# Gradient sweep of an audio tower: the bias add moved from TensorE to ScalarE, and the prologue ordered per engine

### Which function is being tuned?

```python
h = _L0_tok_ref(x, blur)                       # max of 2 rows, 3 taps, stride 2
xn = _layernorm(h)
keys, values = xn @ Wk, xn @ Wv
alr = sigmoid(xn @ Wlr + blr) * 0.1
def _lmm(Ws, bs, x):
    for i in range(2):
        x = x + silu(x @ Ws[i] + bs[i])
    return x
gWs, gbs = grad(sum(mean((_lmm(Ws, bs, keys) - values) ** 2, -1) * alr))
nWs, nbs = adamw_step(Ws, gWs), adamw_step(bs, gbs)
h = h + _lmm(nWs, nbs, xn @ Wq)
h = h + _L0_ffn_ref(_layernorm(h))             # 8 experts, three layers each
```

### What was edited?

The bias of both layers is no longer added by matmuls. Once, a matmul spreads the biases over 125 partitions and VectorE copies them to `bias_rows`; in each step ScalarE writes them into the bank, and the first matmul of the layer accumulates onto them. So that the bank accumulates everywhere, the turns that use these banks now cover the whole bank (128 columns per turn, sources of 128 partitions). The prologue is written out for each engine: the first six rows come first, each weight has its own semaphore, taps and small inputs go through ScalarE's queue (the three taps as one request), VectorE blurs the first pair itself, and the turn of `wq` moves behind the loop. The optimiser uses a tile of its own (`scratch`) for its temporary values in place of `raw_q`.

```diff
 sync:
-                load_rows(0, 0)
-                sp.dma_start(raw_k[:, :, :], wk.rearrange("(k p) n -> p k n", p=128)).then_inc(kw_loaded, 16)
-                for l in range(2):
-                    sp.dma_start(raw_w[:, l], ws[l].rearrange("(k p) n -> p k n", p=128)).then_inc(kw_loaded, 16)
-                for c in range(3):
-                    for a in range(2):
-                        sp.dma_start(blur_w[:, c, a, :], blur[c].broadcast_to([TOK, D])).then_inc(taps_loaded, 16)
...
+                sp.dma_start(rows[:, 0:6, :].rearrange("p r d -> p (r d)"), first_rows[:, 0:6 * D]).then_inc(first_loaded, 16)
+                load_weights(raw_k[:, :, :], wk, k_loaded)
+                load_weights(raw_w[:, 0], ws[0], w0_loaded)
+                sp.dma_start(rows[:, 6:10, :].rearrange("p r d -> p (r d)"),
+                             first_rows[:, 6 * D:10 * D]).then_inc(x_loaded[0], 16)
+                load_weights(raw_v[:, :, :], wv, v_loaded)
+                load_weights(raw_w[:, 1], ws[1], w1_loaded)
+                load_rows(0, 1)
+                load_weights(raw_q[:, :, :], wq, q_loaded)
+                load_rows(0, 2)
 scalar:
+                act.dma_start(blur_w[:, 0:3, :].rearrange("p c d -> p (c d)"),
+                              blur.rearrange("c o d -> o (c d)").broadcast_to([TOK, 3 * D])).then_inc(taps_loaded, 16)
...
+        def write_bias(bank, l):
+            return nc.scalar.copy(pair(bank), bias_rows[:, l].broadcast_to([TOK, 2, D]))
...
                     if s.has(CUR):
+                        if s.has(BACK):
+                            act.wait_ge(dz1t_ready, s.n(BACK))
+                        else:
+                            act.wait_ge(weights_turned, Z1_OPEN)
+                        write_bias(p_z1, 1).then_inc(b1_written, 1)
...
+                    if s.has(CUR) and s.has(NORM):
+                        act.wait_ge(x1t_ready, s.n(CUR))
+                        write_bias(p_z0, 0).then_inc(b0_written, 1)
...
-                gradient_steps(act, step)
+                setup_first()
+                step(Step(0, NORM))
+                act.wait_ge(setup_v, B_COPIED)
+                write_bias(p_z0, 0).then_inc(b0_written, 1)
+                setup_rest()
+                gradient_steps(act, step, 0)
 vector:
+                def first_taps():
+                    h = hbuf[:, 0:2, :]
+                    dve.wait_ge(taps_loaded, 16)
+                    dve.wait_ge(pooled, 1)
+                    for c, out in ((0, h), (1, tap1[:, :, :]), (2, tap2[:, :, :])):
+                        nc.vector.tensor_tensor(out, pool[:, c:c + 3:2, :], blur_w[:, c:c + 1, :].broadcast_to([TOK, 2, D]),
+                                                ALU.mult).then_inc(tok_ops, 1)
...
+                def start():
+                    nc.vector.memset(x1[:, :, :, :], 0.0)
+                    nc.vector.memset(dz1[:, :, :], 0.0).then_inc(setup_v, 1)
+                    pool_rows(Step(0, AHEAD))
...
+                    first_taps()
+                    statistics(Step(0, STAT))
+                    pool_rows(Step(0, AHEAD + 1))
...
+                    nc.vector.tensor_copy(bias_rows[:, :, 0, :], pair(p_z0)).then_inc(setup_v, 1)
...
+                start()
+                gradient_steps(dve, step, 0)
 tensor:
-                        if l is not None:
-                            last = mm(out, bias_on[:, :], bias[:, l, :], start=False, stop=True, skip_group_check=True)
...
-                        layer(p_z0, xt, w_z, 0).then_inc(z0_filled, 1)
+                        pe.wait_ge(b0_written, s.n(CUR))
+                        layer(p_z0, xt, w_z, start=False).then_inc(z0_filled, 1)
                         layer(p_k, xt, w_k).then_inc(k_filled, 1)
...
-                        transposes(p_z1, dz1).then_inc(dz1t_filled, 1)
+                        turn_whole(p_z1, dz1).then_inc(dz1t_filled, 1)
...
+                        pe.wait_ge(b1_written, s.n(CUR))
+                        layer(p_z1, x1_t, w_1, start=False).then_inc(z1_filled, 1)
...
+                def turn_whole(dst, src):
+                    for n in range(2 * KT):
+                        a, k = divmod(n, KT)
+                        last = mm(dst[:, n * 128:(n + 1) * 128], src[:, a, k * 128:(k + 1) * 128], eye[:, :],
+                                  start=n == 0, stop=True, is_transpose=True, skip_group_check=True)
+                    return last
...
+                pe.wait_ge(q_loaded, 16)
+                turn_weights(p_z1, raw_q).then_inc(weights_turned, 1)
```

More of the change, by code:

```diff
@@ L228, in gradient_sweep @@
         p_g1 = psum("p_g1", [128, 512])
-        loaded = sem("loaded")
-        kw_loaded = sem("kw_loaded")
+        first_loaded = sem("first_loaded")
+        k_loaded = sem("k_loaded")
+        w0_loaded = sem("w0_loaded")
+        w1_loaded = sem("w1_loaded")
+        v_loaded = sem("v_loaded")
+        lr_loaded = sem("lr_loaded")
+        b_loaded = sem("b_loaded")
+        end_loaded = sem("end_loaded")
+        q_loaded = sem("q_loaded")
         w_high = sem("w_high")
@@ L330, in turned, with low_turned, turned_whole, gradient_steps @@
             return bank[:, 0:2 * KT * TOK].rearrange("p (a k t) -> p a k t", a=2, k=KT)
-        def low_turned(parts, bank):
-            return nc.vector.tensor_tensor(parts[:, :, LO], turned(bank), parts[:, :, HI], ALU.subtract)
-        adam_parts = (
[L337 to L343, removed]
+        def low_turned(parts, turned_in):
+            return nc.vector.tensor_tensor(parts[:, :, LO], turned_in, parts[:, :, HI], ALU.subtract)
+        def turned_whole(bank):
+            return bank[:, :].rearrange("p (a k t) -> p a k t", a=2, k=KT)[:, :, :, 0:TOK]
+        def write_bias(bank, l):
+            return nc.scalar.copy(pair(bank), bias_rows[:, l].broadcast_to([TOK, 2, D]))
+        adam_parts = (
+            (flat(raw_v[:, :, :]), flat(raw_w[:, 1]), flat(scratch[:, :, :]), flat(wk_t[:, :, :])),
+            (flat(g0_raw[:, :, :]), flat(raw_w[:, 0]), flat(scratch[:, :, :]), flat(raw_k[:, :, :])),
+            (raw_v[0:33], raw_b[:, :, :], scratch[0:33], wk_t[0:33]))
+        def gradient_steps(engine, step, first=AHEAD):
+            for t in range(first, PAIRS):
                 step(Step(0, t))
@@ L388, in _, with load_weights @@
[L388 to L394, removed]
+                def load_weights(dst, src, loaded):
+                    sp.dma_start(dst, src.rearrange("(k p) n -> p k n", p=128)).then_inc(loaded, 16)
@@ L444, in _, with normalizer @@
                                  pattern=[[-1, 128]], channel_multiplier=1).then_inc(consts, 1)
-                po.wait_ge(consts, 2)
-                po.wait_ge(taps_loaded, 128)
+                po.memset(bias_on[:, :].bitcast(F32), 0.0)
+                po.memset(bias[:, :, :].bitcast(F32), 0.0)
+                po.memset(minus_half[:, :], -0.5).then_inc(consts, 1)
+                po.memset(new_bias[:, :, :].bitcast(F32), 0.0)
+                po.memset(ones[:, :].bitcast(F32), 1.0)
+                po.memset(bn_eps[:, :, :], BN_EPS)
+                po.memset(dz_sum[:, :, :, :], 0.0).then_inc(consts, 1)
+                po.wait_ge(consts, 4)
+                po.wait_ge(taps_loaded, 16)
+                def normalizer(s):
+                    po.wait_ge(mv_ready, s.n(STAT))
+                    po.tensor_tensor(var_eps[:, :], mv[:, :, 1], ln_eps[0:TOK, :].broadcast_to([TOK, 2]),
+                                     ALU.add).then_inc(eps_added, 1)
+                    po.wait_ge(eps_added, s.n(STAT))
+                    if s.has(STAT + 2):
+                        po.wait_ge(xn_ready, s.n(STAT + 2))
+                    po.tensor_tensor(rstd[:, s.slot(STAT, 2), :], var_eps[:, :], minus_half[0:TOK, 0:2],
+                                     ALU.pow).then_inc(rstd_ready, 1)
                 def step(s):
+                    ahead = isinstance(s.b, int) and s.b == 0 and s.t == AHEAD + 1
                     if s.has(BACK):
@@ L452, in step @@
                             po.wait_ge(summed1, s.n(BACK + 1))
-                        po.tensor_tensor(dz_sum[:, 1], dz_sum[:, 1], dz1[:, :, :], ALU.add).then_inc(summed1, 1)
+                        po.tensor_tensor(dz_sum[:, 1], dz_sum[:, 1], dz1[0:TOK], ALU.add).then_inc(summed1, 1)
+                    if ahead and s.has(STAT):
+                        normalizer(s)
                     if s.has(TAP):
@@ L488, in step @@
                         po.tensor_tensor(dz_sum[:, 0], dz_sum[:, 0], dz0[:, :, :], ALU.add).then_inc(summed0, 1)
-                gradient_steps(po, step)
+                gradient_steps(po, step, AHEAD + 1)
                 po.wait_ge(summed1, PAIRS * B)
@@ L515, in _ @@
             def _(act):
+                act.dma_start(blur_w[:, 0:3, :].rearrange("p c d -> p (c d)"),
+                              blur.rearrange("c o d -> o (c d)").broadcast_to([TOK, 3 * D])).then_inc(taps_loaded, 16)
```

(158 more changed lines are left out.)

149 lines of the change are left out of this document (62 added, 87 removed).

### What does the profiler show before the change?

One profiled execution on the slowest core, in us unless ns is written; L12 is line 12 of the kernel. 1 busy time (PEld: TensorE's weight loads), 2 busy tenths in 40 slices (PEclk: granted clock), 3 DMA queues, 4 the chain that ended last, 5 costly groups with the idle time before them and its releaser, 6 DMA issues.

```text
span 2610.7 us, 45594 instructions
## 1 busy us (share of the span) xinstructions
PE 2503.4 (96%) x15365; PEld 2237.6 (86%) x15365; DVE 1618.7 (62%) x3320; ACT 1664.9 (64%) x2982; POOL 742.5 (28%) x843
## 2 busy tenths in 40 slices
PE   2999999999569999999999999999999999999998
PEld 2999999999458888888888888888888888888887
DVE  3777777776666656565665656656565665656554
ACT  2666666666346666666666666666676666666665
POOL 5888888885340011010101100011011001101100
PEclk9999999999779999999999999999999999999999
DMA  3232322221330121110112111021211012111000
GB/s 124 102 110 111 114 97 95 98 101 61 89 114 23 32 64 32 55 42 17 49 32 65 33 49 35 15 64 33 60 37 43 23 33 64 32 55 34 24 9 9
DMA packets 82029, 148.85 MB, mean 57 GB/s; under 512 B 5327, under 2 KB 74802, under 8 KB 79794
## 3 DMA queue, kind: packets, MB, share of 16 engines
q1 hardware_dynamic: 81794, 145.97, 17.1%
HBM read 72.22 MB, written 49.15 MB: 46 GB/s over the span
## 4 chain that ended last, share of the span: by engine, by line
PE 70%; POOL 1%; issue 1%; DVE 0%; DMA 0%; SPq 0%; ACT 0%; ACTq 0%; DVEq 0%; POOLq 0%
PE p L1436 61%; PE p_z L1436 7%; PE p_t L1442 2%; POOL ffn_w L1183 0%; DMA acc<-in_L_ffn_W_dram 0%; PE p_z L1506 0%; POOL rstd L1166 0%; POOL feat L1177 0%; SPq L1132 0%; POOL var_eps L1161 0%; SPq L1093 0%; DVE ffn_w L1419 0%; PE p_z L1502 0%; DVE rs L1395 0%; ACT h1f L1198 0%
## 5 line engine op out<-in xcount | busy, mean ns | idle before, releaser
L1436 PEld LDWEIGHTS p<-ffn_w,h2s 128*125 128x125 f32 x4608 | 583.6, 186 | 30.8 <-issue 5.2
L1436 PE MATMUL p<-ffn_w,h2s 128*125 128x256 f32 x4608 | 597.7, 282 | 2.3 <-DVE h2s L1313 2.2
L1436 PE MATMUL p<-h1s,ffn_w 128*128 128x500 f32 x2304 | 565.4, 394 | 1.6 <-DVE h1s L1313 1.6
L1436 PE MATMUL p<-xt_use,ffn_w 128*128 128x500 f32 x2304 | 560.6, 392 | 0.0
L1313 DVE TENSOR_TENSOR h2s<-h2f,h2s 128x500 fp32r<-128x500 f32 x384 | 261.5, 681 | 415.2 <-ACT h2s L1203 413.7
L1436 PEld LDWEIGHTS p<-xt_use,ffn_w 128*128 128x128 f32 x2304 | 426.1, 188 | 80.5
L1436 PEld LDWEIGHTS p<-h1s,ffn_w 128*128 128x128 f32 x2304 | 420.0, 189 | 78.4 <-DVE h1s L1313 2.0
L1198 ACT ACTIVATE h2f<-p,bn_shift,bn_scale 128x500 f32<-128x500 f32 x384 | 295.0, 768 | 296.1 <-PE p L1436 296.0
L1313 DVE TENSOR_TENSOR h1s<-h1f,h1s 128x500 fp32r<-128x500 f32 x384 | 260.8, 679 | 222.1 <-ACT h1s L1203 214.6
L1306 DVE SCALAR_TENSOR_TENSOR acc<-p,gate,acc 125x256 f32<-125x256 f32 x768 | 329.8, 474 | 85.7 <-PE p L1436 59.6
L1198 ACT ACTIVATE h1f<-p,bn_shift,bn_scale 128x500 f32<-128x500 f32 x384 | 299.3, 779 | 15.6 <-PE p L1436 15.6
(11 more groups left out here) (220 smaller groups left out, 3635.5 us busy)
## 6 DMA issues: line engine op xcount, KB each, us to landing
xt_dram<-x_t SPq DMA_DIRECT2D x48, 500.0 KB, 3.3
x_t<-xt_dram SPq DMA_DIRECT2D x96, 250.0 KB, 7.9
xt_use<-xt_new SPq DMA_DIRECT2D x24, 1000.0 KB, 10.0
h_dram<-hbuf SPq DMA_DIRECT2D x24, 500.0 KB
res<-h_dram SPq DMA_DIRECT2D x96, 125.0 KB
out_dram<-acc SPq DMA_DIRECT2D x24, 500.0 KB
rows<-in_x_dram SPq DMA_DIRECT2D x8, 1250.0 KB
rows<-in_x_dram SPq DMA_DIRECT2D x8, 1000.0 KB
```

The lines of the kernel that those rows point to most:

```text
L1436: last = mm(dst, left(h, k), right(g, k), start=start and n == 1, stop=stop and n == 3 * KT, skip_group_check=True)
```

### How fast was the old version?

| what | before |
|---|---|
| median of three runs | 2615.47 us (2612.53 to 2617.08) |
| profiled execution, its own time | 2612.58 us |
| its span | 2610.7 us |
| TensorE busy, whole span | 2503.4 us (96%) |
| VectorE / ScalarE / GpSimd busy | 62% / 64% / 28% |
| TensorE busy, 0 to 70 us | 23.30 us |
| TensorE busy, 130 to 400 us | 269.26 us of 270 |
| the same stretch, VectorE / ScalarE / GpSimd | 198.06 / 171.15 / 225.23 us |
| granted TensorE clock, 130 to 400 us | 1.00 |
| granted TensorE clock, 650 to 720 us (end of the sweep) | 0.78 |

### What was predicted before the run?

TensorE was taken to set the pace of the gradient sweep (busy 269.26 of 270 us). From 2615.5 us, 20 for the loop and 22 for the prologue came off, giving 2573 us, 8 in 10 between 2558 and 2592.

### What happened to the run time?

The edit saved 1.0% of the run time.

The changed kernel takes 2586.61 us (median of four runs, 2585.70 to 2590.17), the kernel before in the same comparison 2615.07 us (four runs). The ratio is 0.9899, 95% interval 0.9887 to 0.9911: 1.0% faster. The profiled execution took 2586.72 us, its span is 2584.7 us.

The account below looks back on a forecast made before the run.

Parts of the forecast that it names:

- The bias in the loop: Gradient sweep's loop: dropping 192 bias matmuls of 0.12 us saves 23 us, counted as 20 after TensorE's small waits return some.
- the strongest way to slower: Loop: ScalarE's late copies hold up both layers, 35 us lost against 22 won, 2628 us; chance of slower 0.03.
- The prologue: Before the loop: rows and taps at about 10 us, first product near 27 instead of 50.97, saving 24 us.
- The step that failed first: Steps following the loop's first: short waits for their rows and the second layer's weight split give 2 us back.
- The step that failed most: Block sweep, after the gradient sweep: untouched, only starts earlier, with no time of its own gained or lost.
- the turn that moved to the end of the sweep: End of the gradient sweep: one more turn and one more copy, hidden or below 1 us.

### Why was the prediction right, and where its sum was wrong?

The forecast was 2573 us, with 2558 to 2592 as the range; measured were 2586.61 us. The direction and the range held. The sum promised 42 us and 28.5 came, near the upper end of the range. The kernel got faster because its first product starts 23.7 us earlier and because its 45 steady steps are 19.0 us shorter without the bias matmuls. These two large terms held; two terms that I had set at 2 us and at nothing failed, both toward slower. The range was wide enough for the two together, though I had foreseen neither: that it held is in part luck.

The bias in the loop: I counted 192 bias matmuls of 0.12 us, 23 us, less 3 us for waits that would come back, with ScalarE's two copies per step hidden in its idle time. Right. A step went from 12.73 to 12.31 us, 19.0 us over the 45 steady steps. With the bias put back on TensorE in the changed kernel the step was 12.73 us again and the kernel took 2605.60 us. The copies of 0.58 us stand in ScalarE's waits for other engines, and the strongest way to slower (late copies that hold up both layers) did not occur. The four matmuls are worth 0.48 us of TensorE's time per step and 0.42 came. TensorE's loading of weights still waits for the split of turned tiles (18.9 us in all from 130 to 600 us, 17.3 in the kernel before); whether that or the wider turns took the missing 0.06 is not shown.

The prologue: I put the first product near 27 us, 24 us earlier than 50.97. It began at 27.26. The reasons were only partly right: I expected the rows at about 10 us, and they came at 12.83. The taps follow 1.9 us behind the start of the first rows' pooling, on VectorE, at 14.69 us, where before they began at 26.33 behind the last of eight tap loads: that is 11.6 us of the 23.7. The other 12.1 came behind the taps, where the first pair's split no longer stands behind the second pair's shift, which had waited for GpSimd until 49.12 us. This is read from the rows; no run separates the parts of the prologue.

The step that failed first: "The following steps then wait a little for their own rows and for the split of the second layer's weights: 2 us back". It was 6.9 us: the first two steps take 32.72 us against 25.82. I had named the following rows and the split of the second layer's weights as what the steps wait for. The rows show something else. Starting earlier meets the next pairs' blur earlier: GpSimd ends the third pair's blur 12.6 us behind the first product, where it was 2.8 us in the kernel before. With VectorE's order changed, so that the first step's sum came 5.9 us earlier, the second step's product still began at 45.81 us and the kernel took 2588.87 us. So the late sum alone doesn't set these steps: in that run the split that the product needs stood, in VectorE's order, behind a shift that waited 2.36 us for GpSimd. A part is TensorE's clock: the second step's product and the one behind it took 4.43 us at a granted clock of 0.63, and 2.94 in the third step at 1.00, so I estimate 1.5 us there. The clock also makes these steps scatter: the kernel before took 25.82 us for them, and 27.66 with 8 instructions added long after them, where the clock from 64 to 68 us was 0.52 and not 1.00. How the rest of the 6.9 us divides stays open.

The step that failed most: "The block sweep is untouched and only starts earlier". This is the main reason why 28.5 and not 42 us came, and it cost 9.7 us. The source of that sweep is unchanged, but 8 more instructions in VectorE's prologue move its loop from 947 to 955 instructions into VectorE's stream. There VectorE waits, behind each jump back, another 1.2 to 1.4 us ahead of its copy of the experts' gates, and TensorE then waits 0.7 to 1.0 us for the split of the second hidden layer: nine times in the loop's ten turns, 8.0 us in all. In all nine a packet of instructions lands 1.3 to 1.4 us before the copy begins, so the trace puts this wait down to the fetching of instructions. With 8 filler instructions ahead of the changed kernel's loop this wait and the longer one at the loop's head went, and the kernel took 2576.47 us, which is 36.8 us below the kernel before (2613.30 us in that comparison) and 3.5 us above the forecast. With the same 8 in the kernel before, which has none of the change, the additional wait appeared and it took 2624.14 us against 2613.30. The change as such is therefore worth about 37 us here; about 10 of them were lost to the place of code that it doesn't touch.

The rest of the forecast held: from the last step to the first expert product the kernels take 109.44 and 109.53 us, so the turn that moved to the end of the sweep cost nothing.

### What carries over to other kernels?

Compare the stages that a change does not touch as well: a stage that should only have moved in time and got longer points to a side effect. Where a loop's turn has a wait without a releaser at its head, look how many instructions stand ahead of it on that engine, and try a few instructions that do nothing before believing that the change itself costs or brings the last half per cent. A prologue that starts the loop earlier gains only what the next stages can follow; ask when the second and third pair are ready, not the first alone. Read the granted clock of such a short stretch before putting its length down to an order of work.

### What did the runs show of the hardware that was not expected?

A loop that is unchanged took 1851.6 to 1852.3 us with 947, 963 or 971 instructions ahead of it on VectorE, and 1861.4 to 1863.5 us with 955, in seven programs, three of the first kind and four of the second. At 947 VectorE waits 2.4 to 2.7 us behind the jump back, and TensorE waits for none of it; at 955 it waits 2.4 to 2.7 us and 1.2 to 1.5 us more a few instructions later; at 963 and 971 it waits not at all. The packets of instructions tell the same: in the changed kernel VectorE's loop fetches five in each turn, and with 8 instructions more ahead of the loop none. Eight instructions that do nothing thus move the whole kernel by 0.4%, down in one program and up in the other.

TensorE's clock in the first steps of the loop differs between executions of the same program. In the kernel before, the first six matmuls of the second step took 0.97 us, at a granted clock of 1.00 from 64 to 68 us. In another execution, where only later code differs, they took 1.64 us, at 0.52, and the first two steps 27.66 us in place of 25.82.
